# Edge loop of a graph-attention layer written out, and the order of work in each chunk's first batch changed

## Chip, cores and metric

The kernel runs on one core of one Trainium2 chip. The metric is the time of one execution on the device in microseconds (us). The median of three runs before the change is 1262.74 us (1259.89 to 1262.88).

## What is computed

A layer over a graph of 3125 nodes with 256 features, 8 heads of 32, and 53125 edges sorted by their destination `dst`: graph attention, a linear mixing term over the same nodes, and a layer of 8 experts. The change touches only the graph attention over the edges:

```python
scores = einsum('ehd,ehd->eh', k[src], q[dst]) * COEF
smax = segment_max(scores, dst)
ex = exp(scores - smax[dst])
denom = segment_sum(ex, dst)
message = segment_sum(v[src] * (ex / denom[dst])[:, :, None], dst)
```

The maximum over each destination's edges is needed before the exponential, and the sums per destination after it.

## The kernel before

The kernel has four stages one after the other: `project_stage` (layer norm, projections, tables of the edges), `edge_stage` (the code above), `sublayer_stage` and `expert_stage`. The edge stage runs from about 160 to 885 us of the span.

**Tiling.** The edges are cut into 440 steps of at most 128 edges (one edge per partition); no step crosses a block of 128 destination nodes. Four steps (`BS`) are a batch: 110 batches. Four batches (`BC`) are a chunk of 16 steps (`CH`): 28 chunks. For the softmax the scores of a chunk, 128 edges by 16 steps times 8 heads, are transposed, so that a row is one head of one step and the scans run along its edges.

**The pipeline.** Each engine runs `over(eng, body)`: its body once for each of 116 batch numbers `first`. Batches 0 to 15 are written out, batches 16 to 95 are a loop on the engine (`Fori`) of `LAPS` = 10 laps of 8 batches (`BODY`), and 96 to 115 are written out again. Inside the loop every count that a wait compares with, and many addresses, are worked out from the lap number in registers (`At.of`). A batch is gathered, multiplied and scored at its own number, and weighted and summed `LAG` = 6 batches later. `ph` is the place of a batch in its chunk (0 to 3); the softmax of a chunk is made in the two batches behind it (`ph` 0 and 1).

**Engines in one batch number** (each engine keeps its own order; semaphores join them):

- GpSimd: four indirect gathers (L873) of key and value rows for the batch into `kv`, a ring of 8 batches; the ring place is free once VectorE has weighted the batch 8 earlier (`weighted_ready`).
- TensorE: on every eighth batch `load_table` first reads 32 registers of addresses (two `TENSOR_LOAD`, L762, and their unpacking, L763). At `ph` 0 it transposes the scores of the chunk behind (`turn_scores`, L1168). Then four `add_up` (L1210, and the small L1214 that clears a bank, which waits for a copy of ScalarE), with `turn_hot` (L1204) between; at `ph` 0 `turn_ends` (L1174) between the second and the third of the four. At `ph` 1 `turn_back` (L1196) and `spread_rise` (L1192) follow. Then `expand` (L1158, 12 matmuls) makes the queries of the next batch; it waits for VectorE's product of this batch, because it overwrites `ps_q`. At `ph` 0 `carry_columns` (L1185, L1186) comes last.
- VectorE: `rescale` (L1025) at `ph` 2; `weight` (L1032) for the batch 6 earlier; at `ph` 0 `sweep` (L1049 to L1058: two scans over the turned scores and two small products); at `ph` 1 `shift` (L1074 to L1088: five operations, which begin when `carry_columns` is done); `multiply` (L1096, keys times queries); at `ph` 0 `run_rows` (L1067, L1069: two short scans over what `turn_ends` made); `score` (L1104, head sums); `one_hot` (L1011).
- ScalarE: copies of finished sums (L948), at `ph` 1 the exponential (L954), and the copies and factors of the softmax.

The chain of the softmax over a chunk is therefore: `turn_scores`, `sweep`, `turn_ends`, `run_rows`, `carry_columns`, `shift`, exponential, `turn_back` and `spread_rise`, `rescale`, and the next `weight`.

Of the kernel before, what the change touches and what calls it, by code (L numbers as in the profile page):

```python
# [22 lines left out]
BODY = RING // BS  # L23
# [742 lines left out]
def edge_stage(nc, z, t, kv_tab, rel_rows):  # L766
# [8 lines left out]
    BATCHES, TIMES = z.BATCHES, z.BATCHES + LAG  # L775
    BC = CH // BS
    LAPS = BATCHES // BODY - 3
    assert BC == 4 and BODY == 2 * BC and LAG == 6 and LAPS > 0
    with ExitStack() as st:
# [53 lines left out]
                                                             sem("started"), sem("banks_clear"))  # L833

        def over(eng, body):
            for first in range(2 * BODY):
                body(At(None, first))
            with eng.Fori(0, LAPS) as i:
                for first in range(2 * BODY, 3 * BODY):
                    body(At(i, first))  # L840
            for first in range((LAPS + 2) * BODY, TIMES):
                body(At(None, first))

        def ring(batch):
# [8 lines left out]
        def by_head(a):  # L853
            return a.rearrange("p s (h c) -> p s h c", h=H)

        with nc.Block() as block:
# [142 lines left out]
            def _(dve):  # L999
# [38 lines left out]
                def pens(at, name):  # L1038
                    row = at.chunk(1, -1)
                    table = t[name][:, row:row + 1, :] if at.i is None else t[name][:, bass.ds(row, 1), :]  # L1040
                    return table.rearrange("p a e -> p (a e)")

                def steps_of(table, at, ahead=0, before=CH):
                    start = at.chunk(CH, ahead - before)
                    return table[:, start:start + CH] if at.i is None else table[:, bass.ds(start, CH)]

                def sweep(at):
                    dve.wait_ge(scores_turned, at.chunk())
                    dve.tensor_tensor_scan(fwd[:, :], pens(at, "pen"), turned_scores, -BIG, ALU.add, ALU.max)\  # L1049
                        .then_inc(swept, 1)  # L1050
                    dve.tensor_tensor_scan(bwd[:, ::-1], pens(at, "pen_back"), turned_scores[:, ::-1], -BIG,
                                           ALU.add, ALU.max).then_inc(swept, 1)
                    if at.first >= 2 * BC:
                        dve.wait_ge(rows_turned, at.chunk(1, -1))
                    dve.wait_ge(swept, at.chunk(2, -1))
                    dve.tensor_scalar(wide[:, 0, :], t["csel"][:, :], fwd[:, P - 1:P], None, ALU.mult).then_inc(spread, 1)
                    dve.wait_ge(swept, at.chunk(2, 0))
                    dve.tensor_scalar(wide[:, 1, :], t["csel"][:, :], bwd[:, 0:1], None, ALU.mult).then_inc(spread, 1)  # L1058

                def run_rows(at):  # L1060
                    dve.wait_ge(rows_turned, at.chunk())
                    if at.first >= 2 * BC:
                        dve.wait_ge(columns_done, at.chunk(1, -1))
                        dve.wait_ge(rise_ready, at.chunk(2, -2))
                    column = at.chunk(CH, -CH)
                    before = run_f[:, column:column + 1] if at.i is None else run_f[:, bass.ds(column, 1)]
                    dve.tensor_tensor_scan(steps_of(run_f, at, 1), steps_of(t["fwd_pen"], at), end_rows[:, 0:CH], before,  # L1067
                                           ALU.add, ALU.max).then_inc(run_done, 1)
                    dve.tensor_tensor_scan(run_b[:, CH - 1::-1], steps_of(t["bwd_pen"], at),  # L1069
                                           end_rows[:, 2 * CH - 1:CH - 1:-1], -BIG, ALU.add, ALU.max).then_inc(run_done, 1)  # L1070
# [28 lines left out]
                def score(at):  # L1099
                    g = at.first  # L1100
                    if g % BC == 0 and g >= 2 * BC:
                        dve.wait_ge(scores_turned, at.chunk(1, -1))
                    dve.wait_ge(prod_done, at.batch(1, 1))
                    dve.tensor_reduce(scores[:, g // BC % 2, g % BC * BS * H:(g % BC + 1) * BS * H]  # L1104
                                      .rearrange("p (s h) -> p s h", h=H), by_head(prod[:, :, :]), AX.X, ALU.add)\
                        .then_inc(score_done, 1)

                def body(at):
                    first, ph = at.first, at.first % BC
                    chunk, g = first // BC, first - LAG  # L1110
                    if ph == 2 and g >= BC:
                        rescale(at, words)
                    if g >= 0:
                        weight(at, g)
                    if ph == 0 and first:
                        sweep(at)
                    if ph == 1 and first > BC:
                        shift(at)
                    if first < BATCHES:
                        multiply(at)  # L1120
                    if ph == 0 and first:
                        run_rows(at)
                    if first < BATCHES:
                        score(at)
                    if first + 2 < BATCHES:
                        one_hot(at.later(2))
                    if ph == BC - 1 and chunk + 2 < CJ:
                        stage(chunk, at.chunk(CH, 2 * CH))
                    if first == 2 and at.i is None:
                        dve.wait_ge(mix_act, 4 + KD)  # L1130
                        for k in range(KD):
                            dve.tensor_tensor(kvT[:, k, :], vk[:, k, :], t["blockmask"], ALU.mult)\
                                .then_inc(mix_masked, 1)
# [13 lines left out]
            def _(pe):  # L1147
# [22 lines left out]
                def turn_ends(at):  # L1170
                    pe.wait_ge(spread, at.chunk(2, 0))
                    if at.first >= 2 * BC:
                        pe.wait_ge(factor_ready, at.chunk(1, -1))
                    pe.matmul(end_rows, t["hsel"][:, :], wide[:, :, :].rearrange("p a c -> p (a c)"),  # L1174
                              start=True, stop=True).then_inc(rows_turned, 1)
# [5 lines left out]
                def carry_columns(at):  # L1181
                    pe.wait_ge(run_done, at.chunk(2, 0))
                    for side, runs in enumerate((steps_of(run_f, at), run_b[:, 1:CH + 1])):
                        cols = after[:, side * CH:(side + 1) * CH]
                        pe.matmul(cols, t["hselT"][:, :], runs, start=True, stop=False)  # L1185
                        last = pe.matmul(cols, t["hselT"][:, :], steps_of(t["seam_pen"], at, side), start=False, stop=True)  # L1186
                    last.then_inc(columns_done, 1)
# [87 lines left out]
                def body(at):  # L1275
                    first, ph = at.first, at.first % BC
                    g = first - LAG
                    if first % BODY == 0:
                        count = BS * min(BODY, TIMES - first)
                        tables["step"] = load_table(pe, f"step{first}", t["node_bank"], at.batch(BS, BS), count, highest)  # L1280
                    j = first % BODY * BS
                    steps = tables["step"][j:j + BS]
                    softmax = ph == 0 and first
                    if softmax:
                        turn_scores(at)
                    if g >= 0:
                        pe.wait_ge(weighted_ready, at.batch(1, 1 - LAG))
                        pe.wait_ge(hot_ready, at.batch(1, 1 - LAG))
                        pe.wait_ge(sums_ready, at.batch(1, 1 - LAG))
                        if ph == 2 and g >= BC:  # L1290
                            pe.wait_ge(scaled, at.chunk(1, -1))
                    for m in range(BS):
                        if g >= 0:
                            add_up(at, m, steps[m] & 3, (steps[m] >> 2) & 3)
                        if m == 1 and 0 <= g + 1 < BATCHES:
                            turn_hot(at.later(1 - LAG))
                        if softmax and m == 1:
                            turn_ends(at)
                    if ph == 1 and first > BC:
                        turn_back(at)  # L1300
                        spread_rise(at)
                    if first + 1 < BATCHES:
                        expand(at.later(1), steps)
                    if softmax:
                        carry_columns(at)
                    if first < len(mixes) and at.i is None:
                        mixes[first]()
# [631 lines left out]
```

## Time and profile before

| | |
|---|---|
| median of three runs | 1262.74 us |
| the profiled execution: its time, its span | 1262.29 us, 1260.6 us |
| TensorE busy, whole span | 1015.3 us (81%) |
| VectorE busy | 778.8 us (62%) |
| ScalarE busy | 463.5 us (37%) |
| GpSimd busy | 595.4 us (47%) |
| mean granted TensorE clock | 0.903 |
| edge stage, 262 to 750 us (nearly the loop of 10 laps), TensorE busy | 411.85 of 488 us, clock 0.93 |

The span is from the first to the last instruction. Engines work side by side, so the shares don't add up to one.
### The profile page before, as it was taken

The numbers are of one execution on the slowest core, as the hardware profiler recorded it, in microseconds if no ns is written. First come the engines' busy times: TensorE is split into PE (matmuls) and PEld (weight loads), VectorE is DVE, ScalarE is ACT, GpSimd is POOL, SyncE is SP. The second block draws the span as 40 slices with busy tenths as digits, with TensorE's granted clock in tenths as the row PEclk, the third lists the DMA queues.
The fourth block names the chain that finished last, engine by engine and source line by source line (L and its number), as shares of the span: only waits on it lengthen the run. The fifth ranks groups of instructions, "written<-read, shape, count | busy, mean of one in ns | idle before, by whom it ended". The sixth has DMA issues, their size and how long they took to land. (4 is left out here: it accounts for less than half of the span.)

```text
span 1260.6 us, 24341 instructions
## 1 busy us (share of the span) xinstructions
PE 1015.3 (81%) x5857; PEld 738.9 (59%) x5858; DVE 778.8 (62%) x1479; ACT 463.5 (37%) x1147; POOL 595.4 (47%) x639
## 2 busy tenths in 40 slices
PE   4979578887978889798888898887898408999996
PEld 3756445555655555555555565554687407778885
DVE  4535246866767668676686776875344305777775
ACT  1312112433434334343343343434211105666563
POOL 4422376757566566575565756760222160322232
PEclk9998888989989899898898998998896558999998
DMA  6352676657567575665665756650335132443430
GB/s 219 138 124 101 221 239 185 195 179 203 160 183 204 170 204 171 181 197 168 186 193 173 202 171 180 208 168 7 118 93 179 25 101 79 104 123 117 134 77 2
DMA packets 90804, 191.71 MB, mean 152 GB/s; under 512 B 18100, under 2 KB 46393, under 8 KB 90750
## 3 DMA queue, kind: packets, MB, share of 16 engines
q0 software_dynamic: 41200, 120.02, 34.1%
q1 hardware_dynamic: 47268, 68.63, 16.8%
q10 hardware_dynamic: 2282, 2.37, 0.6%
q8 instruction: 29, 0.48, 0.1%
q14 instruction: 25, 0.20, 0.1%
HBM read 166.08 MB, written 28.66 MB: 154 GB/s over the span
## 5 line engine op out<-in xcount | busy, mean ns | idle before, releaser
L873 POOL DMA_INDIRECT kv<-kv_tab,index x440 | 442.5, 1006 | 260.4 <-issue 125.2
L1210 PE MATMUL ps_acc<-weighted,hot 128*128 128x264 f32 x880 | 321.1, 469 | 32.2 <-DVE weighted L1032 29.0
L948 ACT ACTIVATE accq<-ps_acc x441 | 171.8, 390 | 373.0 <-PE ps_acc L1210 308.9
L1158 PE MATMUL ps_q<-accq,hotT 128*128 x1320 | 190.6, 282 | 29.6 <-DVE run_b L1140 16.4
L1210 PEld LDWEIGHTS ps_acc<-weighted,hot 128*128 128x128 f32 x880 | 144.5, 206 | 84.3 <-issue 60.8
L1158 PEld LDWEIGHTS ps_q<-accq,hotT 128*128 128x128 bf16 x1320 | 125.3, 97 | 83.7 <-issue 40.5
L1096 DVE TENSOR_TENSOR prod<-kv,ps_q 128x1024 f32<-128x1024 f32 x110 | 133.8, 1216 | 49.2 <-PE ps_q L1158 46.2
L1032 DVE TENSOR_TENSOR weighted<-kv,probs 128x1024 f32<-128x1024 f32 x110 | 133.5, 1215 | 4.1 <-PE ps_acc L1210 4.1
L1104 DVE TENSOR_REDUCE scores<-prod 128x32 f32<-128x1024 f32 x110 | 133.6, 1214 | 3.1 <-issue 0.2
L1623 POOL DMA_INDIRECT out_dram<-yb,token x32 | 50.5, 1580 | 170.2 <-DVE yb L1817 168.8
L1214 PEld LDWEIGHTS ps_acc<-ident 128*128 128x128 bf16 x440 | 45.5, 103 | 94.3 <-issue 66.6
L1214 PE MATMUL ps_acc<-ident 128*128 128x2 bf16 x440 | 76.4, 174 | 20.6 <-ACT accq L948 16.1
L938 ACT ACTIVATE hot<-ps_hot 128x512 f32<-128x512 bf16 x110 | 65.2, 593 | 26.8 <-PE ps_hot L1204 25.3
L1879 PE MATMUL ps_y<-w_hi,hid_hi 128*128 128x256 f32 x256 | 72.9, 285 | 0.3 <-DVE w_lo L1777 0.3
L1879 PE MATMUL ps_y<-w_lo,hid_hi 128*128 128x256 f32 x256 | 72.2, 282 | 0.0
L1879 PE MATMUL ps_y<-w_hi,hid_lo 128*128 128x256 f32 x256 | 72.0, 281 | 0.0
L706 PE MATMUL ps_qkv<-w_part,xnT_now 128*128 128x384 f32 x300 | 71.3, 376 | 0.0
L1049 DVE TENSOR_TENSOR_SCAN fwd<-pen,ps_acc 128x128 f32<-128x128 f32 (+1 forms) x28 | 11.8, 421 | 94.0 <-PE ps_acc L1168 94.0
L1783 DVE TENSOR_TENSOR hid_lo<-hid,hid_hi 128x512 fp32r<-128x512 f32 x64 | 43.5, 689 | 36.5 <-ACT hid_hi L1664 36.4
L1879 PE MATMUL ps_h<-xbT_hi,w_hi 128*128 128x490 f32 x128 | 53.5, 418 | 14.2 <-ACT hid_hi L1664 11.5
L706 PEld LDWEIGHTS ps_qkv<-w_part,xnT_now 128*128 128x128 f32 x300 | 55.3, 206 | 4.8 <-issue 4.8
L1393 POOL TENSOR_TENSOR msg<-accq,rden 128x256 f32<-128x256 f32 x25 | 16.5, 662 | 80.3 <-DVE rden L1370 43.1
(297 smaller groups left out, 1615.5 us busy)
## 6 DMA issues: line engine op xcount, KB each, us to landing
w_raw<-in_L_ffn_w_dram SPq DMA_DIRECT2D x16, 1024.0 KB, 5.5
rel_wide<-rel_rows SPq DMA_DIRECT2D x28, 512.0 KB, 4.9
kv<-kv_tab,index POOLq DMA_INDIRECT x440, 3.7
xnT_rows<-xnT_now SPq DMA_DIRECT2D x25, 256.0 KB, 2.3
kv_tab<-kv SPq DMA_DIRECT2D x25, 256.0 KB, 2.1
xT<-xnT_rows SPq DMA_DIRECT2D x25, 256.0 KB, 2.7
x_buf<-kv SPq DMA_DIRECT2D x8, 520.0 KB, 7.2
xb<-x_buf SPq DMA_DIRECT2D x8, 520.0 KB, 4.7
```

The costliest lines, as they stand in the source:

```text
L706: pe.matmul(ps_qkv[:, n % 2, a, 0:W3], xnT_now[:, n % 3, x_part * KD + k, :], w_parts[w_part][:, k, a * W3:(a + 1) * W3], start=(x_part + ...
L873: pool.indirect_dma_start(kv[:, BS * g % RING + m, :], None, kv_tab, bass.IndirectOffsetOnAxis(ap=index[:, g // BC % 2, column:column + 1] ...
L938: act.activation(hot[:, g % 2, :], turned_hot, ACT.Copy).then_inc(hot_ready, 1)
L948: act.activation(t["acc"][:, tile, :], ps_acc[:, bank, 0:W], ACT.Copy).then_inc(flushed, 1)
L1032: dve.tensor_tensor(weighted[:, g % 2, :, :].rearrange("p s (h c) -> p s h c", c=DH + 1)[:, :, :, 0:DH], values(ring(g)), probs[:, g // BC ...
L1096: dve.tensor_tensor(by_head(prod[:, :, :]), keys(ring(g)), by_head(ps_q[:, :, :]), ALU.mult)\
L1104: dve.tensor_reduce(scores[:, g // BC % 2, g % BC * BS * H:(g % BC + 1) * BS * H] .rearrange("p (s h) -> p s h", h=H), by_head(prod[:, :, ...
L1158: last = pe.matmul(ps_q[:, m, :], hotT[:, g % BODY, m * P:(m + 1) * P], t["q3"][:, bass.ds((steps[m] >> 4) + part * D, D)], start=(part == ...
L1210: pe.matmul(ps_acc[:, bass.ds(bank, 1), 0:W], hot[:, g % 2, m * P:(m + 1) * P], weighted[:, g % 2, m, :], start=False, stop=True, skip_gro ...
L1214: pe.matmul(ps_acc[:, bass.ds(fresh, 1), W:W + 2], t["ident16"][:, :], t["ident16"][:, 0:2], start=True, stop=True, skip_group_check=True)
L1623: pool.indirect_dma_start(out, bass.IndirectOffsetOnAxis(ap=token[:, j, q:q + 1], axis=0), yb[:, j, q, :], None, bounds_check=N - 1, oob_i ...
L1879: last = pe.matmul(out_ps, a, b, start=(n == 0), stop=(n == len(passes) - 1))
```

## The change

Two edits, both in `edge_stage`.

1. `over` no longer uses a loop: all 116 batch numbers are written out on every engine, so `At.i` is always None and all counts and most addresses are constants. `load_table` on every eighth batch stays.
2. The order at `ph` 0. VectorE: before `weight`, `sweep`, `multiply`, `run_rows`, `score`; after `weight`, `multiply`, `sweep`, `score`, `run_rows`. TensorE: `turn_ends` moves from between the `add_up`s to behind `expand`, right ahead of `carry_columns`.

```diff
         def over(eng, body):
-            for first in range(2 * BODY):
-                body(At(None, first))
-            with eng.Fori(0, LAPS) as i:
-                for first in range(2 * BODY, 3 * BODY):
-                    body(At(i, first))
-            for first in range((LAPS + 2) * BODY, TIMES):
+            for first in range(TIMES):
                 body(At(None, first))
...
                         weight(at, g)
-                    if ph == 0 and first:
-                        sweep(at)
                     if ph == 1 and first > BC:
                         shift(at)
                     if first < BATCHES:
                         multiply(at)
                     if ph == 0 and first:
-                        run_rows(at)
+                        sweep(at)
                     if first < BATCHES:
                         score(at)
+                    if ph == 0 and first:
+                        run_rows(at)
...
                             turn_hot(at.later(1 - LAG))
-                        if softmax and m == 1:
-                            turn_ends(at)
                     if ph == 1 and first > BC:
                         turn_back(at)
                         spread_rise(at)
                     if first + 1 < BATCHES:
                         expand(at.later(1), steps)
                     if softmax:
+                        turn_ends(at)
                         carry_columns(at)
```

## Rows read from the trace of the kernel before

**Rows 1.** The page: busy time, share of the span, instructions.

```profile
PE 1015.3 (81%) x5857; PEld 738.9 (59%) x5858; DVE 778.8 (62%) x1479; ACT 463.5 (37%) x1147; POOL 595.4 (47%) x639
```

**Rows 2.** Timeline of TensorE at L1168: start us, duration us, idle time before.

```profile
213.54 0.30 PE L1168 MATMUL ps_acc<-ident,scores 128*128 128x128 f32 x1 [2.99 <-issue]
...
236.62 0.30 PE L1168 MATMUL ps_acc<-ident,scores 128*128 128x128 f32 x1
...
262.18 0.33 PE L1168 MATMUL ps_acc<-ident,scores 128*128 128x128 f32 x1 [3.36 <-issue]
...
468.97 0.47 PE L1168 MATMUL ps_acc<-ident,scores 128*128 128x128 f32 x1 [3.60 <-issue]
...
493.65 0.30 PE L1168 MATMUL ps_acc<-ident,scores 128*128 128x128 f32 x1
...
520.19 0.47 PE L1168 MATMUL ps_acc<-ident,scores 128*128 128x128 f32 x1 [3.65 <-issue]
...
775.91 0.45 PE L1168 MATMUL ps_acc<-ident,scores 128*128 128x128 f32 x1 [3.24 <-issue]
...
799.92 0.30 PE L1168 MATMUL ps_acc<-ident,scores 128*128 128x128 f32 x1
...
825.32 0.30 PE L1168 MATMUL ps_acc<-ident,scores 128*128 128x128 f32 x1 [2.99 <-issue]
```

**Rows 3.** Timeline of TensorE in the chunk that begins with batch 12.

```profile
238.38 0.23 PE L1174 MATMUL ps_mixed<-wide,hsel 128*8 128x32 f32 x2
...
238.54 0.71 PE L1210 MATMUL ps_acc<-weighted,hot 128*128 128x264 f32 x2
...
241.80 0.39 PE L1185 MATMUL ps_mixed<-run_f,hselT 8*128 8x16 f32 x2
...
242.79 0.71 PE L1210 MATMUL ps_acc<-weighted,hot 128*128 128x264 f32 x2
...
246.12 0.17 PE L1214 MATMUL ps_acc<-ident 128*128 128x2 bf16 x1 [0.60 <-ACT accq L948]
...
249.10 0.71 PE L1210 MATMUL ps_acc<-weighted,hot 128*128 128x264 f32 x2 [0.74 <-DVE weighted L1032]
```

**Rows 4.** Timeline of VectorE in the same chunk.

```profile
240.35 0.33 DVE L1011 TENSOR_SCALAR hotT<-rel_wide,lane_big 128x512 bf16<-128x512 bf16 x1
...
240.61 1.21 DVE L1032 TENSOR_TENSOR weighted<-kv,probs 128x1024 f32<-128x1024 f32 x1
...
242.89 0.19 DVE L1074 TENSOR_TENSOR picked<-ps_mixed,csel 128x32 f32<-128x32 f32 x1 [1.07 <-PE ps_mixed L1186]
...
247.65 1.22 DVE L1032 TENSOR_TENSOR weighted<-kv,probs 128x1024 f32<-128x1024 f32 x1
...
248.78 1.21 DVE L1096 TENSOR_TENSOR prod<-kv,ps_q 128x1024 f32<-128x1024 f32 x1
```

**Rows 5.** Waits of 262 to 750 us: who waited, for whom, total, times, longest.

```profile
POOL kv L873 <- DVE weighted L1032: 98.7, 28, 5.3
...
DVE fwd L1049 <- PE ps_acc L1168: 65.8, 19, 5.5
```

**Rows 6.** Line 762, whole kernel: count, shortest, median and longest in ns.

```profile
L762 PEldq TENSOR_LOAD <-node_bank x30: 522/1108/1125, 160.5 to 869.2; - x30
```

**Rows 7.** Stretches: length, busy us (count) per engine, granted clock, DMA.

```profile
214.00:219.00 5.00, 5.00 (x25) 3.35 (x26) 4.83 (x10) 2.62 (x8) 1.98 (x3) 0.66 0.68 199
...
237.00:250.00 13.00, 11.57 (x74) 7.86 (x74) 11.74 (x21) 5.49 (x17) 10.26 (x10) 1.00 0.68 184
...
776.00:781.50 5.50, 5.50 (x20) 3.44 (x21) 4.35 (x10) 2.01 (x7) 2.04 (x3) 0.50 0.60 183
```

**Rows 8.** Timeline of TensorE and VectorE in the last chunk.

```profile
872.72 0.22 PE L1174 MATMUL ps_mixed<-wide,hsel 128*8 128x32 f32 x2
...
872.98 0.23 DVE L1067 TENSOR_TENSOR_SCAN run_f<-fwd_pen,run_f,ps_mixed 8x16 f32<-8x16 bf16 x1 [0.73 <-PE ps_mixed L1174]
...
873.23 1.19 DVE L1032 TENSOR_TENSOR weighted<-kv,probs 128x1024 f32<-128x1024 f32 x1
```

## The prediction

> **What bounds the kernel now.** I read the page first. The reader is to see in it that no engine fills the span, TensorE coming nearest with 1015.3 us [rows 1], so it is the order of the work that has to be followed. Both edits lie in the edge stage, and every engine of it repeats itself every 8 batches, so I measured the period on TensorE's timeline, at the transposition that opens each chunk [rows 2]. Inside the loop one lap lasts 520.19 - 468.97 = 51.22 us, and ten of them are 512 us. Where the same 8 batches are already written out, the front one lasts 262.18 - 213.54 = 48.64 us and the back one 825.32 - 775.91 = 49.41 us. That is the first edit, measured within the kernel before.
>
> Then the timelines of TensorE and VectorE through one written-out chunk [rows 3, 4] and the waits [rows 5], to see what sets the pace. From the first `add_up` of `ph` 2 (249.10) TensorE works with no wait for VectorE until it ends `carry_columns` in the next `ph` 0. Then VectorE begins `shift` (242.89; it had been idle for 1.07 us) and from there has no idle time until it has weighted at `ph` 2 (247.65), for which TensorE again waits 0.74 us. Of TensorE's waits in `ph` 1 the one ahead of the last L1214 (246.12, 0.60 us, for a ScalarE copy queued behind the exponential) hangs on `shift` as well. So the path is: TensorE through `ph` 2, 3 and 0, then `shift`, exponential, `turn_back`, `rescale`, `weight`, then TensorE again. VectorE's work in `ph` 0 is not on it. It waits there for TensorE: 65.8 us in 19 chunks ahead of the scans [rows 5]. GpSimd's gathers are not on it either: they wait 98.7 us in these ten laps for ring places [rows 5], almost 10 us a lap.
>
> **Edit 1, the loop.** What goes is the branch and the register work for counts and addresses. What stays is `load_table`: two loads of about 1.11 us each and their unpacking [rows 6], which is most of the idle time ahead of every second transposition, 3.60 us in the loop and 2.99 us where it is written out [rows 2]. So the large stall doesn't go; only 0.6 us of it does.
>
> The price per lap is read from the two written-out periods: 51.22 - 48.64 = 2.58 and 51.22 - 49.41 = 1.81 us, mean 2.2. The front period ends with the entry into the loop, whose idle time is 3.36 instead of 2.99 us, so that without the loop it would be 48.27 and the most that a lap can save is 2.95 us. The two differ in the clock. At the front the chunk behind the table load takes 23.08 us, at the back 24.01 us; in 214 to 219 us the granted clock is 0.66, in 776 to 781.5 us it is 0.50, so the back one has run about twice as long at 1.2 GHz [rows 7]. In the loop both transpositions behind a load take 0.47 us like the back one's 0.45 us, not 0.30 us: every lap starts at the lower level. At equal clock (the back one) the chunk behind the load goes from 24.68 to 24.01 us and the other from 26.54 to 25.40 us. I take 2.2 us since the new laps will meet both cases: 10 x 2.2 = 22.0 us. The idle time at the entry (3.36) and at the exit (3.24) also goes to 2.99: 0.6 us. Edit 1 gives -22.6 us; bounds -18.7 (10 x 1.81) and -30.1 (10 x 2.95).
>
> **Edit 2, VectorE's order.** `multiply` ahead of `sweep` fills time in which VectorE waits for `turn_scores`. The product is needed by `expand`, which TensorE reaches only after its four `add_up`s, so an earlier product ends no wait of TensorE: I cost it at nothing. What hides it is TensorE's own work without a pause, the 5.2 us from the transposition (236.62) to `carry_columns` (241.80) [rows 2, 3]. If `expand` did wait for the product, an earlier product would gain up to the 1.1 us that the product takes of VectorE.
>
> **Edit 2, the ends.** Before, `turn_ends` (238.38), `run_rows` and their latencies lay beside the third and fourth `add_up` and `expand`. Now `turn_ends` is issued behind `expand`, `run_rows` can't begin until it is done, and `carry_columns` waits for `run_rows`. On VectorE, `run_rows` waits at the head of the queue, and `one_hot`, the `weight` of `ph` 1 and `shift` stand behind it; TensorE's `add_up`s of `ph` 1 wait for that `weight`. Step by step, in the written-out chunk [rows 3, 4]:
>
> - TensorE is at `carry_columns` at 241.80; without `turn_ends` in the middle (238.54 - 238.38 = 0.16) at 241.64. There it starts `turn_ends`.
> - In the last chunk `run_rows` starts 872.98 - 872.72 = 0.26 us after `turn_ends`, and the next VectorE operation 0.25 us after that (873.23) [rows 8]. So `run_rows` at 241.90, `one_hot` at 242.15.
> - `one_hot` takes 240.61 - 240.35 = 0.26 us of VectorE, `weight` 248.78 - 247.65 = 1.13 us: `shift` can begin at 243.54 instead of 242.89, 0.65 us later.
> - `carry_columns` can start at about 242.4 and took 242.89 - 241.80 = 1.09 us up to `shift`: 243.5, the same. Neither bounds it more than the other.
>
> From `shift` on the path is as before and 0.65 us late: 28 chunks x 0.65 = +18.2 us. Bounds: nothing, if the shift of 0.65 us is made good further on; and 1.07 us, by which TensorE's first `add_up` of `ph` 1 moves (`weight` begins at 242.41, ends 1.22 later at 243.63, and 0.23 us more for the wait, which I take from 249.10 - (247.65 + 1.22); instead of 242.79), if that delay reached the end: +30.0 us. I take 0.65 because the last L1214 of `ph` 1 waits for the exponential's queue, not for the `add_up`s, and these have 0.60 us of idle time ahead of it to lose [rows 3].
>
> The gathers: `weight` of `ph` 1 comes 1.8 us later (242.41 for 240.61), and so does the ring place that one gather in four batches waits for. With nearly 10 us of such waiting a lap [rows 5] against 2.2 us that a lap gets shorter, it stays hidden.
>
> **The sum.** 1262.3 (the profiled execution's own time, 0.4 us under the median) - 22.6 + 18.2 = 1257.9, so 1258 us. With the bounds of both edits it goes from 1232 to 1274. A measurement of this kernel can tell about 0.3%, 3.8 us, so the forecast lies just at the edge of a gain.
>
> **Rivals.**
>
> *The new pauses cost the clock.* In each `ph` 0 TensorE now pauses 0.6 us before and 0.4 us after `carry_columns`, itself a second of tiny matmuls. The clock falls after idle time: it is at 0.50 behind the 3.24 us of idle time at 775.91 [rows 2, 7]. Against: in the written-out chunk, where pauses of 0.60 and 0.74 us follow each other in `ph` 1 and 2, it stays at 1.00 (237 to 250) [rows 3, 7]. Price: a further stretch at 1.2 GHz costs a chunk about 24.01 - 23.08 = 0.93 us. If all 28 chunks paid: 1258 + 26 = 1284. This is the case that ends slower: it decides from 9 chunks of 28 on (9 x 0.93 = 8.4, above 1266). I take a third of the chunks for its time, 1258 + 9 = 1267. The Trainium skill, "TensorE: Matmul & The Clock Gate", in the section on psum-queue depth-cycling, says that short idle times between groups of matmuls, if frequent enough, make the clock swing between its two levels. By that rule this rival holds. The trace so far bears a fall of the clock out only for the long pauses of about 3 us; I give this rival 2 in 10.
>
> *Every lap keeps the long slow stretch*, as inside the loop now. Then edit 1 gives 18.7 us and the time is 1262. For it: all laps in the loop look like that. Against: two of the written-out transpositions behind a load (213.54, 825.32) take 0.30 us [rows 2]. 2 in 10.
>
> *The ends cost next to nothing*, because the 0.65 us is absorbed in `ph` 1 and 2. Then 1262.3 - 22.6 + 28 x 0.2 = 1245. Against: VectorE has no idle time there. 1 in 10.
>
> *Writing out changes nothing*, as the laps' cost would be TensorE's own work: 1262.3 + 18.2 = 1280. Against: the two written-out periods [rows 2]. Well under 1 in 20.
>
> **How the numbers follow.** Likeliest, with 1 in 2, is the sum: 1258 us, its own range 1251 to 1263. With the clock rival above and the absorbed ends below, 8 in 10 lies in 1245 to 1270. Faster by over 0.3% (under 1259): half of the likeliest and the absorbed ends, and a little of the others, 0.47. Within 0.3%: 0.31. Slower: most of the clock rival and the tail of the bounds, 0.22.
>
> **What would show it.** Right: a period of 8 batches of 49.8 to 50.8 us (49.0 on the mean, plus 2 x 0.65) instead of 51.22, with idle time of 3.0 us ahead of every second L1168; L1174 directly ahead of L1185, with about 0.6 us between them; the first `add_up` behind `carry_columns` waiting 0.4 us for `weight`; VectorE's wait moved from ahead of L1049 to ahead of L1067. Wrong: a granted clock of 0.50 behind chunks without a table load (clock rival); a distance from L1174 to L1074 unlike 1.9 us; products that wait for the gathers.

## The result, and the profile after

The changed kernel takes 1285.03 us (median of 4 runs, 1280.23 to 1291.26) beside 1262.81 us for the kernel before (median of 4, 1259.89 to 1267.37): 1.0173 times as long, 95% interval 1.014 to 1.0205. Run again on another chip it took 1275.31 us (10 runs, 1271.51 to 1286.97) beside 1263.08 us, ratio 1.0086, interval 1.0051 to 1.0121. It is slower in both, by 12 to 22 us; the forecast was 1258 us, with bounds of 1232 and 1274 us.

Its profiled execution took 1280.23 us, span 1278.4 us. The page's busy times answer to [rows 1], the clock row is its granted clock in 40 slices. (Lines of the edge stage stand 5 lower than before: L1163 is `turn_scores`, L1169 `turn_ends`, L1180 and L1181 `carry_columns`, L1205 `add_up`, L1062 `run_rows`, L1069 the first of `shift`, L1027 `weight`.)

```profile
PE 1030.7 (81%) x5857; PEld 756.4 (59%) x5857; DVE 777.4 (61%) x1479; ACT 466.2 (36%) x1146; POOL 588.5 (46%) x639
...
PEclk9999798998989989998899899987697558999998
```

TensorE executes as many instructions as before and is busy for 15 us more: a first sign that the same work ran at a lower clock. Next the transpositions that open the chunks, as in [rows 2]:

```profile
314.25 0.30 PE L1163 MATMUL ps_acc<-ident,scores 128*128 128x128 f32 x1 [2.99 <-issue]
...
337.94 0.30 PE L1163 MATMUL ps_acc<-ident,scores 128*128 128x128 f32 x1
...
365.29 0.30 PE L1163 MATMUL ps_acc<-ident,scores 128*128 128x128 f32 x1 [2.99 <-issue]
...
390.11 0.30 PE L1163 MATMUL ps_acc<-ident,scores 128*128 128x128 f32 x1
...
417.45 0.30 PE L1163 MATMUL ps_acc<-ident,scores 128*128 128x128 f32 x1 [2.99 <-issue]
...
441.70 0.30 PE L1163 MATMUL ps_acc<-ident,scores 128*128 128x128 f32 x1
...
467.84 0.30 PE L1163 MATMUL ps_acc<-ident,scores 128*128 128x128 f32 x1 [2.98 <-issue]
```

The idle time ahead of every second one is 2.99 us, as forecast. The chunks without a table load last 27.35 us (from 337.94), 27.34 (390.11) and 26.14 (441.70); those behind a load 23.69 (314.25), 24.82 (365.29) and 24.25 (417.45). So chunks of one kind differ by up to 1.2 us. Eight batches last 390.11 - 337.94 = 52.17 us and 441.70 - 390.11 = 51.59 us, where the forecast had 49.8 to 50.8 us. To see why, the stretch of a few us behind `carry_columns` in a long chunk (from 337.94) and in a short one (from 441.70); columns as in [rows 7]:

```profile
345.90:349.30 3.40, 3.40 (x16) 2.23 (x14) 3.29 (x6) 1.97 (x5) 2.49 (x3) 0.53 0.65 182
449.50:453.50 4.00, 3.77 (x28) 2.52 (x25) 3.85 (x7) 2.83 (x9) 2.99 (x4) 1.00 0.48 138
```

The granted clock is 0.53 in the one and 1.00 in the other. Over the 27 chunks from batch 8 to 112, the clock shows such a stretch behind `carry_columns` in 18: in 11 of the 13 chunks without a load between 12 and 108 (all but those of batches 44 and 60) and in 7 of the 14 others, there as a second one after that of the load. This is the sign that the prediction had named for its clock rival. The work around it on TensorE, in the chunk that begins at 337.94:

```profile
343.11 0.23 PE L1169 MATMUL ps_mixed<-wide,hsel 128*8 128x32 f32 x2
343.74 0.39 PE L1180 MATMUL ps_mixed<-run_f,hselT 8*128 8x16 f32 x2 [0.41 <-DVE run_b L1064]
...
344.43 0.37 PE L1181 MATMUL ps_mixed<-seam_pen,hselT 8*128 8x16 f32 x2
345.30 0.71 PE L1205 MATMUL ps_acc<-weighted,hot 128*128 128x264 f32 x2 [0.50 <-DVE weighted L1027]
...
352.40 0.71 PE L1205 MATMUL ps_acc<-weighted,hot 128*128 128x264 f32 x2 [0.98 <-DVE weighted L1027]
```

and on VectorE (`run_rows`, which waits for `turn_ends`, and the first operation of `shift`):

```profile
343.37 0.23 DVE L1062 TENSOR_TENSOR_SCAN run_f<-fwd_pen,run_f,ps_mixed 8x16 f32<-8x16 bf16 x1 [1.99 <-PE ps_mixed L1169]
...
345.00 0.17 DVE L1069 TENSOR_TENSOR picked<-ps_mixed,csel 128x32 f32<-128x32 f32 x1
```

The two new pauses of TensorE are there, 0.41 and 0.50 us, VectorE's wait has moved to ahead of `run_rows` (1.99 us), and from `turn_ends` to `shift` it is 345.00 - 343.11 = 1.89 us.

Last, the edge stage and the sublayer stage as a whole, first before, then changed (columns again as in [rows 7]):

```profile
155.30:890.30 735.00, 613.55 (x3535) 399.08 (x3535) 511.32 (x808) 278.36 (x810) 442.49 (x440) 0.92 0.60 177
890.60:954.40 63.80, 58.45 (x400) 50.96 (x400) 31.63 (x81) 11.23 (x29) 16.47 (x25) 0.95 0.35 104
```

```profile
154.20:899.00 744.80, 621.70 (x3535) 410.23 (x3535) 509.24 (x808) 281.25 (x810) 434.96 (x440) 0.91 0.61 176
...
899.30:972.00 72.70, 67.31 (x400) 58.75 (x400) 32.12 (x81) 11.23 (x29) 16.43 (x25) 0.81 0.30 91
```

The span is 17.8 us longer. The edge stage takes 9.8 us more, what lies ahead of it 1.1 us less, and the sublayer stage 8.9 us more, though its code was not touched: the same 400 matmuls, at a granted clock of 0.81 instead of 0.95.

### The profile page after: what moved, and what is told of

Same layout as the page of the kernel before. It is cut to its first block and busy times, and to the rows that moved or that the text cites. A ratio compares the mean times of both kernels' runs of the same rounds, so it can differ in the third digit from the quotient of the medians.

```text
span 1278.4 us, 22984 instructions
## 1 busy us (share of the span) xinstructions
PE 1030.7 (81%) x5857; PEld 756.4 (59%) x5857; DVE 777.4 (61%) x1479; ACT 466.2 (36%) x1146; POOL 588.5 (46%) x639
## 5 line engine op out<-in xcount | busy, mean ns | idle before, releaser
L868 POOL DMA_INDIRECT kv<-kv_tab,index x440 | 435.0, 989 | 275.7 <-DVE weighted L1027 141.0
L1205 PE MATMUL ps_acc<-weighted,hot 128*128 128x264 f32 x880 | 333.4, 491 | 44.4 <-DVE weighted L1027 39.7
L1153 PE MATMUL ps_q<-accq,hotT 128*128 x1320 | 192.0, 283 | 26.1 <-DVE run_b L1135 17.4
L1205 PEld LDWEIGHTS ps_acc<-weighted,hot 128*128 128x128 f32 x880 | 154.4, 219 | 99.2 <-issue 80.6
L1153 PEld LDWEIGHTS ps_q<-accq,hotT 128*128 128x128 bf16 x1320 | 126.3, 98 | 80.3 <-issue 38.2
L1027 DVE TENSOR_TENSOR weighted<-kv,probs 128x1024 f32<-128x1024 f32 x110 | 133.4, 1214 | 3.4 <-PE ps_acc L1205 3.4
L1062 DVE TENSOR_TENSOR_SCAN run_f<-fwd_pen,run_f,ps_mixed 8x16 f32<-8x16 bf16 x28 | 6.6, 235 | 79.3 <-PE ps_mixed L1169 79.3
```

What stands on the lines that cost most here:

```text
L868: pool.indirect_dma_start(kv[:, BS * g % RING + m, :], None, kv_tab, bass.IndirectOffsetOnAxis(ap=index[:, g // BC % 2, column:column + 1] ...
L1027: dve.tensor_tensor(weighted[:, g % 2, :, :].rearrange("p s (h c) -> p s h c", c=DH + 1)[:, :, :, 0:DH], values(ring(g)), probs[:, g // BC ...
L1153: last = pe.matmul(ps_q[:, m, :], hotT[:, g % BODY, m * P:(m + 1) * P], t["q3"][:, bass.ds((steps[m] >> 4) + part * D, D)], start=(part == ...
L1205: pe.matmul(ps_acc[:, bass.ds(bank, 1), 0:W], hot[:, g % 2, m * P:(m + 1) * P], weighted[:, g % 2, m, :], start=False, stop=True, skip_gro ...
```

## The experiments

### Each edit by itself

Only the loop written out:

```diff
-            for first in range(2 * BODY):
-                body(At(None, first))
-            with eng.Fori(0, LAPS) as i:
-                for first in range(2 * BODY, 3 * BODY):
-                    body(At(i, first))
-            for first in range((LAPS + 2) * BODY, TIMES):
+            for first in range(TIMES):
                 body(At(None, first))
```

> Only the first edit: the edge loop written out, the old order at ph 0. Theory A (the loss is all of the second edit: 0.65 us a chunk of delay, and TensorE's clock, which falls after the new pauses at ph 0): about 1240 us, 8 batches in 48.3 to 49.4 us, granted clock 0.50 only behind the table loads, sublayer stage about 64 us as before. Theory B (the written-out code itself costs time that the two written-out periods of before did not show, in the edge stage or in the stages behind it): 1270 us or more, or a sublayer stage of 70 us or more as in the changed kernel.

Measured: 1241.79 us (1239.17 to 1243.7), ratio 0.982, interval 0.9759 to 0.9882. Two chunks of its TensorE timeline, then its edge stage:

```profile
336.43 0.30 PE L1163 MATMUL ps_acc<-ident,scores 128*128 128x128 f32 x1
...
361.81 0.30 PE L1163 MATMUL ps_acc<-ident,scores 128*128 128x128 f32 x1 [2.98 <-issue]
...
385.19 0.30 PE L1163 MATMUL ps_acc<-ident,scores 128*128 128x128 f32 x1
```

```profile
156.30:867.00 710.70, 598.42 (x3535) 391.84 (x3535) 509.20 (x808) 276.51 (x810) 452.66 (x440) 0.94 0.63 184
```

25.38 and 23.38 us make 48.76 us per 8 batches; the sublayer stage lasts 64.0 us, and no chunk from batch 12 to 104 has a stretch at 0.50 behind `carry_columns`. Theory A. Written-out code costs nothing here, and edit 1 is worth 22 us, for which the forecast had 22.6.

Only the new order, the loop kept (the second half of the change's diff, `over` as before):

> Only the second edit: the loop of 10 laps kept, the new order at ph 0. Theory A: 1263 + 18 for the delay = 1281 us, and more where the clock falls 7 to 8 us into a chunk, up to 1295 us; laps of 52.5 us or more. Theory B: at most 1281 us, with laps of 51.2 to 52.5 us and no new stretches at the lower clock.

Measured: 1314.63 us (1311.21 to 1322.29), ratio 1.0396, interval 1.0319 to 1.0473. Its edge stage, and one chunk of a lap without a stretch at the lower clock behind `carry_columns` (here L1168 is `turn_scores`):

```profile
159.60:944.90 785.30, 648.19 (x3535) 423.43 (x3535) 510.39 (x808) 282.67 (x810) 441.62 (x440) 0.88 0.57 166
```

```profile
573.56 0.30 PE L1168 MATMUL ps_acc<-ident,scores 128*128 128x128 f32 x1
...
601.20 0.47 PE L1168 MATMUL ps_acc<-ident,scores 128*128 128x128 f32 x1 [3.61 <-issue]
```

The edge stage is 50 us longer than before, at a mean clock of 0.88. Even the chunk shown, 27.64 us, is 1.1 us longer than the 26.54 us in [rows 2], where a written-out one is 0.65 to 0.8 us longer (see the next section): inside the loop the delay of the ends is dearer. Why it is dearer was not tried. Theory A in kind; both theories had set the size too low.

### The clock

The changed kernel, its two pauses filled with transpositions that nobody reads:

```diff
+                def fill(at, count):
+                    if at.first >= LAG:
+                        pe.wait_ge(hot_ready, at.batch(1, 2 - LAG))
+                    for n in range(count):
+                        m = n & 3
+                        pe.transpose(ps_h[:, 512 + m * P:512 + (m + 1) * P], t["pen"][:, m, :], t["ident16"][:, :])
...
                         turn_ends(at)
+                        fill(at, 4)
                         carry_columns(at)
+                        fill(at, 4)
```

> The changed kernel with idle work for TensorE in the two pauses at ph 0: four transpositions of a constant into an unused half of the ps_hot bank between turn_ends and carry_columns, and four behind carry_columns; nobody reads them. They take about 0.4 us each time at full clock, so they fit into the pauses of 0.4 and 0.5 us. Theory A: the stretches at 0.50 that begin 7 to 8 us into a chunk are gone, those behind the table loads stay; 1258 to 1265 us. Theory B (the pauses' own length is the whole loss, the clock only an accompaniment): no faster than the changed kernel, 1280 us or more.

Measured: 1256.45 us (10 runs, 1250.68 to 1264.49), ratio 0.993, interval 0.9892 to 0.9969: 19 us or more below the changed kernel, by work that was added. That is theory A in kind, 2 us under its range. The first `add_up` behind the second filler (L1212 here), a stretch behind it, and the edge stage:

```profile
341.68 0.71 PE L1212 MATMUL ps_acc<-weighted,hot 128*128 128x264 f32 x2 [0.17 <-DVE weighted L1027]
```

```profile
342.30:345.70 3.40, 3.17 (x23) 2.12 (x22) 3.31 (x5) 2.54 (x9) 2.52 (x3) 1.00 0.61 171
...
153.80:881.60 727.80, 619.70 (x3759) 405.66 (x3759) 509.50 (x808) 280.35 (x810) 435.32 (x440) 0.94 0.62 180
```

The clock is at 1.00 where it was at 0.53, and no chunk from batch 12 to 104 has a stretch at the lower level other than that of the load. The delay is still in: chunks without a load take 26.0 to 26.2 us, beside 25.1 to 25.5 with the written-out loop alone (0.8 us more), and most of those with a load and one short stretch at 0.50 take 23.6 to 24.0 us, beside 23.0 to 23.4 (0.65 us more). So the two parts of the loss come apart. Against the written-out loop alone (710.7) the delay is 727.8 - 710.7 = 17.1 us of the edge stage, and the clock 744.8 - 727.8 = 17.0 us.

This split is rough. Between the transpositions of batch 12 and batch 112 alone, 609.6 us in the written-out loop, 629.3 in the filled kernel and 642.0 in the changed one, the two parts are 19.7 and 12.7 us. And the filled kernel isn't quite the changed one without its falls: of the 13 table loads from batch 8 to 104, 7 have a stretch at 0.50 of twice the length there, 4 in the written-out loop alone, and 1 in the changed kernel. Some of the first part is therefore clock too, and the falls beside `carry_columns` cost somewhat more than the second.

Only one of the two pauses filled (`fill(at, 4)` and `fill(at, 0)`, and the other way round):

> The changed kernel with four idle transpositions in the first of the two pauses only (between turn_ends and carry_columns); the second pause, ahead of the add_up of ph 1, stays. Theory A1 (the clock falls on the sum of the idle time around carry_columns, so that filling half of it is enough): about 1257 us and no stretch at 0.50 that begins 7 to 8 us into a chunk. Theory A2 (the pause that is left is enough for it): 1270 to 1285 us with most of these stretches still there.

> The same with the four idle transpositions in the second pause only (behind carry_columns); the first stays. Theory A1: about 1257 us and the stretches gone. Theory A2: 1270 to 1285 us with most of them still there.

Measured: 1270.33 us (10 runs, 1264.65 to 1278.17), ratio 1.0059, interval 1.0031 to 1.0086; and 1271.16 us (10 runs, 1267.09 to 1276.3), ratio 1.0063, interval 1.0037 to 1.0089. The pause that was left and a stretch behind it, with the first pause filled:

```profile
342.70 0.71 PE L1212 MATMUL ps_acc<-weighted,hot 128*128 128x264 f32 x2 [0.56 <-issue]
```

```profile
343.50:346.90 3.40, 3.40 (x14) 2.21 (x13) 3.16 (x5) 1.97 (x5) 2.75 (x3) 0.50 0.60 170
```

and with the second filled:

```profile
346.03 0.36 PE L1187 MATMUL ps_mixed<-run_f,hselT 8*128 8x16 f32 x2 [0.50 <-DVE run_b L1064]
```

```profile
348.40:351.80 3.40, 3.40 (x14) 2.10 (x12) 3.12 (x5) 1.97 (x5) 2.79 (x3) 0.50 0.65 178
```

Theory A2: with a single pause of 0.5 us left beside `carry_columns` the clock still falls, in 12 and in 13 of the 13 chunks without a load. The edge stages are 738.1 and 740.4 us. So filling one pause buys 6.7 or 4.4 of the 17.0 us.

### The place of `turn_ends` and VectorE's order

```diff
+                    if softmax:
+                        turn_ends(at)
                     if first + 1 < BATCHES:
                         expand(at.later(1), steps)
                     if softmax:
-                        turn_ends(at)
                         carry_columns(at)
```

> The changed kernel with turn_ends moved ahead of expand instead of behind it; VectorE's order stays new. run_rows then runs beside expand, so carry_columns and shift are not late. Theory A (all of the loss hangs on the place of turn_ends): both the 0.65 us a chunk and the fall of the clock go, 1240 to 1246 us, as with the written-out loop alone. Theory C (VectorE's new order costs something by itself): 1255 us or more.

Measured: 1242.5 us (1240.66 to 1245.61), ratio 0.9825, interval 0.9762 to 0.9887, as with the written-out loop alone. The ends and the columns:

```profile
333.80 0.22 PE L1169 MATMUL ps_mixed<-wide,hsel 128*8 128x32 f32 x2
334.05 1.79 PE L1153 MATMUL ps_q<-accq,hotT 128*128 x12
335.77 0.39 PE L1180 MATMUL ps_mixed<-run_f,hselT 8*128 8x16 f32 x2
```

`run_rows` runs beside `expand` (L1153), and `carry_columns` follows with no pause. Theory A: both parts of the loss hang on one line of TensorE's order. VectorE's order is worth nothing beside it, as it was costed: the edge stage is 708.3 us, 2.4 us less than with the written-out loop alone.

### The changed kernel again

> The changed kernel once more, nothing altered, for a second profile. If the 27 us at 0.50 at the start of the sublayer stage belong to this kernel, they are there again and the stage lasts about 72.7 us. If they come and go from one execution to the next, as one profile in the kernel with turn_ends ahead of expand but not in the filled one suggests, the stage may be 64 us. Edge stage: 740 to 755 us either way, with stretches at 0.50 in at least 9 of the chunks without a table load.

Measured: 1275.31 us (the runs given at the top). Its edge stage, and 27 us of its sublayer stage:

```profile
161.40:905.60 744.20, 621.24 (x3535) 407.60 (x3535) 509.35 (x808) 280.71 (x810) 435.30 (x440) 0.91 0.60 176
...
908.90:936.00 27.10, 26.19 (x106) 22.88 (x106) 8.15 (x20) 2.68 (x7) 5.69 (x9) 0.50 0.34 108
```

The edge stage repeats within 1 us, with a stretch at 0.50 behind `carry_columns` in 10 of the 13 chunks without a load. TensorE is busy for 26.19 of 27.10 us and yet stays at 0.50; the sublayer stage takes 72.5 us. This profiled execution, 1286.97 us, is the longest of the ten, but not for this stage: it is 6.7 us above the first profile of the same kernel (1280.23 us), and its edge stage begins 7.2 us later (161.4 beside 154.2). And 67.5 to 72.5 us were also measured for this stage in the kernel with `turn_ends` ahead of `expand` and in the three below, about 64 us in the kernel before and in the other five. So up to 9 us hang on how long the clock stays down at the start of that stage. What decides it I can't say; the fall in the edge stage doesn't, as the kernels that fill one pause have it and take 64.0 us there. It was not tried by itself.

### A smaller table load

If pauses cost the clock, the 3.0 us of the table load cost it too. Built on the kernel with `turn_ends` ahead of `expand`, 16 registers per 4 batches instead of 32 per 8, read at `ph` 2:

```diff
-                    if first % BODY == 0:
-                        count = BS * min(BODY, TIMES - first)
+                    if first % BC == 2 or first == 0:
+                        count = BS * min(BC if first else 2, TIMES - first)
+                        tables["from"] = first
                         tables["step"] = load_table(pe, f"step{first}", t["node_bank"], at.batch(BS, BS), count, highest)
-                    j = first % BODY * BS
+                    j = (first - tables["from"]) * BS
```

> The kernel with turn_ends ahead of expand, and TensorE's table of 32 registers per 8 batches read as two of 16, each at ph 2, where TensorE waits about 0.75 us for VectorE anyway. Theory A (the idle time of 3.0 us is what drops the clock behind each load, and part of a shorter one hides): the chunk behind a load from 23.2 to 24.4 down to 22.3 us, 3.0 us less idle time and twice about 0.8 us more per 8 batches, a period of 46 to 47 us instead of 48.9; 1205 to 1220 us. Theory D (two loads cost as much as one of double size, and the clock falls behind each): 1240 us or more.

Measured: 1231.7 us (1227.71 to 1234.35), ratio 0.9732, interval 0.9678 to 0.9787. It lies between the theories, 12 us above the range of A and 8 us under that of D. The pause at `ph` 2 and the edge stage:

```profile
420.12 0.89 PE L1205 MATMUL ps_acc<-weighted,hot 128*128 128x264 f32 x2 [1.74 <-issue]
```

```profile
158.20:854.50 696.30, 595.82 (x3535) 391.55 (x3535) 511.06 (x808) 280.59 (x810) 453.05 (x440) 0.95 0.64 188
```

The clock fell behind this pause in 12 of the 26 chunks from batch 8 to 108 (the next expectation has 13). The next two move it (`first % BC == 0`, and `first % BC == 3 or first == 0`):

> As the kernel with two table loads of 16 registers, but read at ph 0 ahead of turn_scores instead of at ph 2. At ph 2 the pause was 1.74 us, 3 to 4 us behind another of 0.6 us, and the clock fell there in 13 of 26 chunks. At ph 0 the load stands alone: a pause of about 1.6 us, none of it hidden. Theory A (one pause of 1.6 us with no other near it leaves the clock alone): no stretches at 0.50 behind the loads, 48 us per 8 batches, 1228 to 1236 us. Theory D (1.6 us alone is enough to drop the clock): stretches behind most of them, 1240 us or more.

> The same with the two loads at ph 3, between TensorE's busiest stretches. Theory A: as at ph 0, 1228 to 1236 us, no stretches at 0.50 behind the loads. Theory D: 1240 us or more.

Measured at `ph` 0: 1229.18 us (1227.27 to 1231.63), ratio 0.9735, interval 0.9676 to 0.9793: the lowest median of all, but no different from the load at `ph` 2 by its ratio (0.9732). Its transpositions, and the stretch from batch 12 to 108:

```profile
402.74 0.30 PE L1163 MATMUL ps_acc<-ident,scores 128*128 128x128 f32 x1 [1.44 <-issue]
...
426.62 0.30 PE L1163 MATMUL ps_acc<-ident,scores 128*128 128x128 f32 x1 [1.43 <-issue]
...
450.52 0.30 PE L1163 MATMUL ps_acc<-ident,scores 128*128 128x128 f32 x1 [1.43 <-issue]
```

```profile
235.70:808.50 572.80, 486.39 (x3024) 316.62 (x3025) 444.77 (x695) 240.50 (x696) 405.47 (x384) 1.00 0.67 198
```

The clock is at 1.00 for 573 us, and every one of these chunks takes 23.7 to 24.1 us. At `ph` 3: 1249.27 us (9 runs, 1244.3 to 1254.65), ratio 0.9892, interval 0.9863 to 0.9921. There the pause is longer and the clock falls behind it in 10 of 26 chunks:

```profile
426.00 0.71 PE L1205 MATMUL ps_acc<-weighted,hot 128*128 128x264 f32 x2 [1.67 <-issue]
```

```profile
426.30:429.70 3.40, 3.40 (x15) 2.29 (x14) 2.02 (x4) 1.68 (x5) 2.49 (x4) 0.58 0.71 208
```

At `ph` 0 theory A fits. At `ph` 3 neither does: the time is that of D, but the clock falls behind fewer than half of the loads. The same load leaves the clock alone in one place and drops it in another, and its pause is not equally long there (1.43, 1.67 and 1.74 us).

## Why the prediction was wrong

- **Edit 1, -22.6 us**: right. By itself it gave 22 us, with the table load's 2.98 us left and periods like that of 48.76 us.
- **VectorE's order, nothing**: right; 1242.5 beside 1241.79 us, measured together with `turn_ends` ahead of `expand`.
- **The ends, 0.65 us a chunk, +18.2 us**: right. From `turn_ends` to `shift` 1.89 us, for which the working had 241.64 to 243.54; in all 17.1 us of the edge stage by the filled kernel, some of it clock.
- **The clock, nothing in the sum, 2 in 10 as a rival**: this is the step that failed. The rival that had been set aside is what happened. The argument against it was that pauses of 0.60 and 0.74 us in `ph` 1 and 2 leave the clock at 1.00 [rows 3, 7]. The pauses of 0.41 and 0.50 us in `ph` 0 are shorter, and still it fell in 18 of 27 chunks. To fill one pause was not enough, to fill both was. What sets the place apart is that `carry_columns`, eight small matmuls, lies between the pauses. With no pause beside it, as in the kernel before and in the written-out loop alone, it leaves the clock at 1.00; that the two together are the reason is argued, as no run has such pauses without it. The price was low too: a further stretch costs 27.34 - 26.14 = 1.2 us in a chunk without a load, not 0.93. In all 17.0 us of the edge stage, where a third of the chunks at 0.93 us had been put at 9.
- "The trace so far bears a fall of the clock out only for the long pauses of about 3 us" was not so either. Near batch 4 the kernel before has no table load, and its clock fell at 187.6 us behind a pause of 0.69 us and, 7 us before the fall, one of 1.46 us:

```profile
180.31 1.76 PE L1158 MATMUL ps_q<-accq,hotT 128*128 x12 [1.46 <-DVE prod L1096]
...
185.35 1.13 PE L1262 MATMUL ps_acc<-weighted,kv 128*128 128x256 f32 x4 [0.69 <-ACT mix_rhs L905]
...
187.60:198.00 10.40, 8.23 (x34) 5.96 (x34) 6.79 (x16) 1.26 (x4) 7.56 (x8) 0.51 0.62 178
```

- **The sublayer stage**: no step spoke of it. It gave 8.9 us in the profiled execution. Its cause stays open, and so does whether it belongs to the change: both profiles of the changed kernel have it, and so have four other kernels, two of which are the fastest measured.
- **The sum**: -22.6 + 18.2 held to 2 us, and the filled kernel, which is the change without the new falls of the clock, took 1256.45 us where the sum had 1258, in periods of 629.3 / 12.5 = 50.3 us, inside the forecast's 49.8 to 50.8. That it comes so close is in part luck, as its stretches behind the loads were longer. The profiled execution of the changed kernel missed the forecast by 22 us. The clock accounts for it: 17.0 us in the edge stage and 8.9 us in the sublayer stage, in sum 4 us too many, which is within what the time ahead of the edge stage differs by from profile to profile (152.9 to 161.4 us).
- The Trainium skill, "TensorE: Matmul & The Clock Gate", in the section "A second HAM failure mode: psum-queue depth-cycling", says that short idle times between groups of matmuls, if frequent, make the clock swing between its levels. The trace agrees: 0.53 in one chunk and 1.00 in another of the same kind.
- "Every lap keeps the long slow stretch" did not occur: of the 13 loads from batch 8 to 104, 1 has the long stretch in the changed kernel and 4 in the written-out loop alone. The other two rivals did not occur either.

## What to carry to other kernels

When an instruction moves to where TensorE must wait for its answer, price the wait twice: as delay on the path, and as a risk to the clock for the work behind it, here about as much again. The length of a pause in another place of the same kernel is no proof that this one is harmless: read the granted clock behind it. A pause that must stay may be cheaper in two halves: the table load of 3.0 us halved and read at each chunk's start gave about 11 us more than moving the ends alone (ratios 0.9735 and 0.9825), and 33 us against the kernel before. Where the halves go has to be tried: at `ph` 3 they gave all of that back (0.9892).

## What the hardware showed that I had not expected

- Adding 8 idle transpositions to a chunk made the kernel faster by 19 to 29 us (1256.45 against 1275.31 and 1285.03).
- A pause of 1.43 us in every chunk left the clock at 1.00 from batch 12 to 108; pauses of 1.67 and 1.74 us elsewhere in the same order of work dropped it in 10 and 12 of 26 chunks. The runs do not tell the length from the place.
- Even a pause of 3.0 us does not always drop it. In the kernel with `turn_ends` ahead of `expand` the clock stayed at 1.00 behind 2 of the 13 table loads from batch 8 to 104:

```profile
749.77 0.30 PE L1163 MATMUL ps_acc<-ident,scores 128*128 128x128 f32 x1 [2.98 <-issue]
...
749.80:757.00 7.20, 6.84 (x43) 4.78 (x44) 4.51 (x12) 2.90 (x8) 3.29 (x4) 1.00 0.51 148
```

- At the start of the sublayer stage TensorE stayed at 0.50 for 27.1 us while busy for 26.19 us of them.
- In a lap of a loop the ends' delay cost 1.1 us a chunk, written out 0.65 to 0.8 us.
